# Attention scores in three single PSUM banks, a ring of four banks, and one products set per unit, in a macaron transformer block

## The chip, the core and the metric

The kernel runs on one core of one Trainium2 chip. The metric is the device time of one execution in microseconds; smaller is better. PE is the matmul engine (TensorE), DVE the vector engine, ACT the scalar engine, POOL is GpSimd, and SP issues DMAs. PSUM, into which PE writes, has eight banks of 128 x 512 fp32 here.

## The reference

The input is 8 x 512 tokens of 128 channels. The block runs a feed-forward half, an RWKV-like recurrence, and the same half again:

```python
x = x + 0.5 * ffn(layernorm(x), ...)
x = x + attn(layernorm(x), ...)        # recurrence with decay, per head of 64
x = x + 0.5 * ffn(layernorm(x), ...)

def ffn(x, ...):
    x = x + msa(layernorm(x), w_qkv, w_proj)   # 16 heads of 8
    return x + moe(layernorm(x), ...)          # 8 experts, argmax gate

def msa(x, w_qkv, w_proj):
    attn = softmax(q @ k.T / sqrt(8))          # 512 x 512 per head and batch
    return (attn @ v) @ w_proj
```

The change lies in `msa`, which therefore runs twice.

## The kernel before

`mixer_phase` computes the attention and the routing. It goes through 8 batches of 512 tokens (`b`), each in 4 groups of 4 heads (`g`), each in 4 steps of 128 tokens (`u`). One such step is called a unit here: 16 units per batch, 128 per stage, 256 in all. G = 4b + g numbers the groups.

In a unit PE makes three kinds of matmuls. `score(G + 2, u, h)` (L646 to L655) makes the scores of head h, 128 queries by 512 keys, for the group two ahead; only their row maxima are wanted. DVE takes the maxima in `reduce_pair` (L982 to L987), two heads in one instruction, from the four banks `psS`: a pair of heads has two banks, so two pairs are in flight, and a pair's first score waits (`s_read`) until the pair before the last is read. When all units of a group are reduced, POOL splits the negated maxima into two parts (`split_max`, L526 to L535), PE turns them (`turn_max`), ACT copies them, and SP places them as extra rows beside the queries. `exponent(G, u, n)` (L657 to L661) then makes the scores of the current group transposed, 128 keys by 512 queries, with the maximum subtracted in the matmul; ACT takes exp of them (L933) into `probs`. `pv(unit, part)` (L663 to L675) multiplies the exponentials of the unit before with the values: four heads side by side in four column groups of 32, all into bank 7 (`psO`), in two parts of 256 queries each. The time order of PE is written out: score 0, exponent, score 1, exponent, products part 0, score 2, exponent, score 3, exponent, products part 1 (in unit 1 of a group part 0 comes after the third exponent), and then the side jobs of the unit.

The side jobs (`jobs`, L386 to L412) are the work of neighbouring batches: normalised tokens turned, q, k and v projections of batch b + 2, output projection, second norm, gate and rank of batches b - 1 and b - 2, the turned maxima, and the turned attention output. Their PE results and the exponents share a ring of three banks (`RINGS`), which is handed out in the order of use; a user waits until the one three places before it has been read (`ring_free`). DVE has side work of its own between the reductions, in an order that is also written out: `stats_of`, `norm_both`, `invert`, `add`, `row_stats`, `row_moments`, `halve`, `norm_rows`, `choose`, `places`. Each engine runs its queue in order.

fp32 matmuls (products, projections) appear in the trace as two instructions each; scores and exponents are of another type (fp32r) and appear as one.

Of the kernel before, what the change touches and what calls it, by code (L numbers as in the profile page):

```python
# [10 lines left out]
AX_X = mybir.AxisListType.X  # L11
ds = bass.ds

P = 128
# [283 lines left out]
def mixer_phase(nc, ps, s, x_all, z_all, rows, expert, first_row, xs, qd, kd, load=None):  # L298
    with Phase(nc) as ctx:
# [74 lines left out]
        psS = ps[:, 0:4, :]  # L374
        RINGS, FIRST_RING = 3, 4
# [64 lines left out]
        with nc.Block() as block:  # L440
# [59 lines left out]
            def _(pool):  # L500
# [26 lines left out]
                def split_max(G):  # L527
# [3 lines left out]
                    wait_apart(pool, pool_passed, (s_read, 8 * G + 8), *before)  # L531
# [81 lines left out]
            def _(pe):  # L613
# [32 lines left out]
                def score(G, u, h):  # L646

                    g = G % NG
                    n = 8 * G + 2 * u + h // 2
                    if h % 2 == 0 and n >= 2:  # L650
                        pe.wait_ge(s_read, n - 1)
                    mm = t.matmul(psS[:, h, :], qs[g][score_rows(h), h // 2, u * P:(u + 1) * P],  # L652
                                  ks[g][score_rows(h), h // 2, :], start=True, stop=True)
                    if h % 2:
                        mm.then_inc(s_ready, 1)  # L655
# [7 lines left out]
                def pv(unit, part):  # L663

                    g, u = unit // TPB % NG, unit % TPB
                    if part == 0:
                        pe.wait_ge(e_read, 4 * unit + 4)
                    here = slice(part * T // 2, (part + 1) * T // 2)
                    for h in range(GROUP):
                        last = t.matmul(psO[VW * h:VW * (h + 1), here], vs[g][:, u, h, :], probs[u % 2][:, h, here],  # L670
                                        start=(g % SHARE == 0 and u == 0 and part == 0),
                                        stop=(g % SHARE == SHARE - 1 and u == TPB - 1 and part == 1))
                    if part:
                        last.then_inc(pv_unit, 1)
# [113 lines left out]
                for b, g in steps_in_order:  # L788
                    G = NG * b + g
                    ahead = G + 2 <= LAST  # L790
                    for u in range(TPB):
# [6 lines left out]
                        def values(part):  # L798
                            if u == 1 and part == 0:
                                pe.wait_ge(v_staged, G + 1)  # L800
                                if g % SHARE == 0 and G:
                                    pe.wait_ge(o_kept, shared(b, g))
                            if unit:
                                pv(unit - 1, part)

                        if ahead:
                            score(G + 2, u, 0)
                        exponent(G, u, 0)
                        if ahead:
                            score(G + 2, u, 1)  # L810
                        exponent(G, u, 1)
                        if u != 1:
                            values(0)
                        if ahead:
                            score(G + 2, u, 2)
                        exponent(G, u, 2)
                        if u == 1:
                            values(0)
                        if ahead:
                            score(G + 2, u, 3)  # L820
                        exponent(G, u, 3)
                        values(1)
# [3 lines left out]
                for part in range(2):  # L826
                    pv(TPB * NG * B - 1, part)
# [112 lines left out]
            def _(vec):  # L940
# [41 lines left out]
                def reduce_pair(G, u, pair):  # L982
                    vec.wait_ge(s_ready, 8 * G + 2 * u + pair + 1)
                    if u == 0 and pair == 0 and G >= 2:
                        vec.wait_ge(split_done, G - 1)
                    v.tensor_reduce(maxima[G % 2][:, :, pair, u:u + 1], psS[:, 2 * pair:2 * pair + 2, :], AX_X,  # L986
# [1086 lines left out]
```

## Time and profile before

| what | before |
|---|---|
| median of 3 runs | 1472.13 us (1472.07 to 1477.34) |
| the profiled execution | 1473.18 us, span 1471.4 us |
| PE busy | 1230.9 us (84%) |
| DVE busy | 1042.9 us (71%) |
| ACT busy | 860.7 us (58%) |
| POOL busy | 553.6 us (38%) |
| mean granted PE clock | 0.909 of full speed |
| first attention stage | about 57 to 461 us |
| second attention stage | about 928 to 1330 us |

The rest of the span is the experts' work after each attention stage and the recurrence between them. A busy share of the whole span mixes these stages; what follows reads the attention stages alone. A duration is that of one instruction from start to end; successive instructions of an engine can overlap, so the distance between starts tells what an instruction costs there.

### The profile page before, as it was taken

How to read it: one execution, taken by the hardware profiler on the slowest of the kernel's cores; microseconds unless marked ns; L12 is line 12 of the kernel's file. 1: busy time of each engine (PE TensorE's matmuls, PEld its weight loads, DVE VectorE, ACT ScalarE, POOL GpSimd, SP SyncE). 2: the span in 40 equal slices, each digit the busy share in tenths (PEclk: the TensorE clock that was granted, in tenths of full speed). 3: DMA queues.
4: the chain of work that ended last, by engine and by line, in shares of the span. 5: the costliest groups of instructions: out<-in, count | busy, mean ns of one | idle time of the engine just before them, and what ended most of it. 6: DMA issues, size and time to landing. Idle time of an engine off the chain costs nothing. (4 is left out here: it accounts for less than half of the span.)

```text
span 1471.4 us, 36051 instructions
## 1 busy us (share of the span) xinstructions
PE 1230.9 (84%) x12512; PEld 661.3 (45%) x12513; DVE 1042.9 (71%) x1842; ACT 860.7 (58%) x1742; POOL 553.6 (38%) x797
## 2 busy tenths in 40 slices
PE   2799999999997596398888754999999999993893
PEld 1234444444443596145455442344444444442893
DVE  3889988988992332478788745888898988963232
ACT  2288877778775353444334411588788778881451
POOL 6122324323212354355676536222332431222462
PEclk9599999999999799599999955799999999996896
DMA  4322442222110121100000003122122122100224
GB/s 117 71 74 74 130 121 68 82 71 73 55 36 9 53 67 47 42 2 3 3 2 2 3 1 87 57 75 65 49 82 73 53 81 66 56 15 30 56 66 122
DMA packets 81540, 82.40 MB, mean 56 GB/s; under 512 B 16249, under 2 KB 53724, under 8 KB 81392
## 3 DMA queue, kind: packets, MB, share of 16 engines
q1 hardware_dynamic: 72560, 69.88, 16.7%
q0 software_dynamic: 4608, 8.44, 1.8%
q10 hardware_dynamic: 4224, 2.10, 0.5%
q8 instruction: 94, 1.54, 0.4%
q14 instruction: 54, 0.44, 0.1%
HBM read 50.42 MB, written 29.93 MB: 55 GB/s over the span
## 5 line engine op out<-in xcount | busy, mean ns | idle before, releaser
L986 DVE TENSOR_REDUCE maxima<-ps 128x2 f32<-128x1024 f32 x512 | 616.2, 1222 | 89.8 <-PE ps L652 88.5
L933 ACT ACTIVATE probs<-ps 128x512 f32<-128x512 f32 x1024 | 550.8, 600 | 120.3 <-PE ps L660 109.7
L652 PE MATMUL ps<-k_stack,q_stack 62*128 62x512 f32 x1024 | 390.0, 473 | 39.0 <-DVE maxima L986 21.7
L660 PE MATMUL ps<-q_stack,k_stack 64*128 64x512 f32 x1024 | 396.3, 464 | 4.2 <-ACT q_whole L869 3.4
L670 PE MATMUL ps<-probs,v_stack 128*32 128x256 f32 x4096 | 329.6, 394 | 0.9 <-ACT probs L933 0.4
L652 PEld LDWEIGHTS ps<-k_stack,q_stack 62*128 62x128 f32 x1024 | 160.1, 194 | 235.9 <-issue 138.3
L660 PEld LDWEIGHTS ps<-q_stack,k_stack 64*128 64x128 f32 x1024 | 159.2, 187 | 30.5 <-ACT q_whole L869 8.6
L670 PEld LDWEIGHTS ps<-probs,v_stack 128*32 128x32 f32 x4096 | 81.7, 108 | 166.6 <-issue 148.3
L532 POOL CAST neg_wide<-maxima 128x16 fp32r<-128x16 f32 x64 | 12.6, 196 | 286.7 <-DVE maxima L986 286.7
L1299 POOL DMA_INDIRECT expert_out<-yt,number x80 | 78.3, 979 | 72.4 <-POOL number L1295 44.1
L1276 DVE COPY w_now<-w 128x512 f32 x80 | 34.6, 433 | 80.1 <-issue 42.2
L1234 PE MATMUL ps<-xT,w_now 128*128 128x128 f32 x640 | 89.7, 285 | 0.2
L1241 PE MATMUL ps<-w,hidT 128*128 x640 | 84.7, 276 | 0.0
L1234 PEld LDWEIGHTS ps<-xT,w_now 128*128 128x128 f32 x640 | 80.9, 198 | 3.0 <-issue 2.4
L1257 ACT ACTIVATE xT<-ps,ln_b,ln_w 128x128 f32<-128x128 f32 x80 | 36.6, 457 | 73.1 <-PE ps L1228 73.1
L1241 PEld LDWEIGHTS ps<-w,hidT 128*128 128x128 f32 x640 | 78.2, 193 | 0.1
L558 POOL DMA_INDIRECT sorted<-rows,slot x64 | 63.6, 994 | 37.8 <-issue 20.8
L542 POOL TENSOR_TENSOR rows<-o_rows,inv 128x128 f32<-128x128 f32 x64 | 30.8, 501 | 122.1 <-DVE inv L993 122.1
L1262 ACT ACTIVATE hidT<-ps 128x512 f32<-128x512 f32 x80 | 47.8, 597 | 40.3 <-PE ps L1234 39.8
L1731 POOL TENSOR_TENSOR r_kx<-r_kx,r_k_factor 128x512 f32<-128x512 f32 x48 | 61.6, 1284 | 9.8 <-PE ps L1909 6.4
L1712 POOL TENSOR_TENSOR r_mixed<-r_shift,zT 128x512 f32<-128x512 f32 x40 | 58.7, 1474 | 16.0 <-DVE r_shift L1588 16.0
L1281 DVE COPY yt<-ps 128x128 f32<-128x128 f32 x80 | 23.3, 291 | 48.8 <-PE ps L1241 48.1
(208 smaller groups left out, 1622.7 us busy)
## 6 DMA issues: line engine op xcount, KB each, us to landing
q_stack<-q_split SPq DMA_DIRECT2D x256, 64.0 KB
k_stack<-k_split SPq DMA_DIRECT2D x512, 32.0 KB
q_split<-q_parts SPq DMA_DIRECT2D x16, 512.0 KB, 2.7
k_split<-k_parts SPq DMA_DIRECT2D x16, 512.0 KB, 3.6
xt<-sorted SPq DMA_DIRECT2D x80, 64.5 KB
w<-in_L_ffn_w SPq DMA_DIRECT2D x16, 256.0 KB, 3.0
rows<-expert_out SPq DMA_DIRECT2D x16, 256.0 KB, 4.5
x_all<-in_L_attn_x SPq DMA_DIRECT2D x8, 256.0 KB, 5.1
```

Of the source, the lines that this page charges most:

```text
L558: pool.indirect_dma_start(xs, bass.IndirectOffsetOnAxis(ap=slot[:, i:i + 1], axis=0), rows[:, i, :], None).then_inc(scattered, 16)
L652: mm = t.matmul(psS[:, h, :], qs[g][score_rows(h), h // 2, u * P:(u + 1) * P], ks[g][score_rows(h), h // 2, :], start=True, stop=True)
L660: t.matmul(ring("e", G, u, n), ks[G % NG][half(h), h // 2, u * P:(u + 1) * P], qs[G % NG][half(h), h // 2, :], start=True, stop=True).then ...
L670: last = t.matmul(psO[VW * h:VW * (h + 1), here], vs[g][:, u, h, :], probs[u % 2][:, h, here], start=(g % SHARE == 0 and u == 0 and part = ...
L933: a.activation(probs[u % 2][:, h, :], ring("e", G, u, n), ACT.Exp, scale=float(DK) ** -0.5).then_inc(e_read, 1)
L986: v.tensor_reduce(maxima[G % 2][:, :, pair, u:u + 1], psS[:, 2 * pair:2 * pair + 2, :], AX_X, ALU.max, negate=True).then_inc(s_read, 1)
L1234: last = t.matmul(psH[o][:, c * P:(c + 1) * P], w1_now[o][:, c * P:(c + 1) * P], xT[o][:], start=True, stop=True)
L1241: last = t.matmul(psY[i][:, 0:P], hidT[i][:, c, :], s["w2"][:, ds(second_expert, 1), c, :], start=(c == 0), stop=(c == HC - 1))
L1262: a.activation(hidT[o][:].rearrange("p c t -> p (c t)"), psH[o], ACT.Gelu_apprx_tanh).then_inc(hidT_kept, 1)
L1299: pool.indirect_dma_start(ys, bass.IndirectOffsetOnAxis(ap=number[out_slot][:], axis=0), yt[out_slot][:], None, bounds_check=TOK - 1, oob_ ...
L1712: g.tensor_tensor(mixed[f][:], shift[f % 2][:], x, ALU.add).then_inc(mixed_ready.sem, 1)
L1731: g.tensor_tensor(dst[:].rearrange("p (k m) -> p k m", m=m), src[:].rearrange("p (k m) -> p k m", m=m), k_factor[l][:].rearrange("p n two ...
```

## The change

Scores: one bank per head, three in turn, instead of four banks in two pairs. Each score waits until the score three before it has been read. DVE reduces one head per instruction (`reduce_head`), 1024 instructions of 128x512 instead of 512 of 128x1024. The bank set free goes to the ring, which now has four. The products of a unit are four matmuls over all 512 queries (eight instructions in the trace) after the unit's four scores and four exponents, in place of two sets over 256 queries each. Nothing else is moved.

```diff
--- before.py
+++ after.py
@@ -371,8 +371,9 @@
         scattered, padded = sem("scattered"), sem("padded")
         vector_step = sem("vector_step")
 
-        psS = ps[:, 0:4, :]
-        RINGS, FIRST_RING = 3, 4
+        SCORES = 3
+        psS = ps[:, 0:SCORES, :]
+        RINGS, FIRST_RING = 4, SCORES
         psO = ps[:, 7, :]
         PER_LOAD = 16 * 12
         PLACED = 16 * 2
@@ -528,7 +529,7 @@
 
                     m = maxima[G % 2][:].rearrange("p e h q -> p e (h q)")
                     before = [(rows_turned, G)] if G else []
-                    wait_apart(pool, pool_passed, (s_read, 8 * G + 8), *before)
+                    wait_apart(pool, pool_passed, (s_read, GROUP * TPB * (G + 1)), *before)
                     g_.tensor_copy(neg_parts[:, :, 0, :], m).then_inc(split_step, 1)
                     wait_apart(pool, pool_passed, (split_step, G + 1))
                     g_.tensor_tensor(neg_parts[:, :, 1, :], m, neg_parts[:, :, 0, :].bitcast(F32),
@@ -646,13 +647,11 @@
                 def score(G, u, h):
 
                     g = G % NG
-                    n = 8 * G + 2 * u + h // 2
-                    if h % 2 == 0 and n >= 2:
-                        pe.wait_ge(s_read, n - 1)
-                    mm = t.matmul(psS[:, h, :], qs[g][score_rows(h), h // 2, u * P:(u + 1) * P],
-                                  ks[g][score_rows(h), h // 2, :], start=True, stop=True)
-                    if h % 2:
-                        mm.then_inc(s_ready, 1)
+                    n = GROUP * TPB * G + GROUP * u + h
+                    if n >= SCORES:
+                        pe.wait_ge(s_read, n - SCORES + 1)
+                    t.matmul(psS[:, n % SCORES, :], qs[g][score_rows(h), h // 2, u * P:(u + 1) * P],
+                             ks[g][score_rows(h), h // 2, :], start=True, stop=True).then_inc(s_ready, 1)
 
                 def exponent(G, u, n):
                     h = E_ORDER[n]
@@ -660,18 +659,15 @@
                     t.matmul(ring("e", G, u, n), ks[G % NG][half(h), h // 2, u * P:(u + 1) * P], qs[G % NG][half(h), h // 2, :],
                              start=True, stop=True).then_inc(e_ready, 1)
 
-                def pv(unit, part):
+                def pv(unit):
 
                     g, u = unit // TPB % NG, unit % TPB
-                    if part == 0:
-                        pe.wait_ge(e_read, 4 * unit + 4)
-                    here = slice(part * T // 2, (part + 1) * T // 2)
+                    pe.wait_ge(e_read, 4 * unit + 4)
                     for h in range(GROUP):
-                        last = t.matmul(psO[VW * h:VW * (h + 1), here], vs[g][:, u, h, :], probs[u % 2][:, h, here],
-                                        start=(g % SHARE == 0 and u == 0 and part == 0),
-                                        stop=(g % SHARE == SHARE - 1 and u == TPB - 1 and part == 1))
-                    if part:
-                        last.then_inc(pv_unit, 1)
+                        last = t.matmul(psO[VW * h:VW * (h + 1), :], vs[g][:, u, h, :], probs[u % 2][:, h, :],
+                                        start=(g % SHARE == 0 and u == 0),
+                                        stop=(g % SHARE == SHARE - 1 and u == TPB - 1))
+                    last.then_inc(pv_unit, 1)
 
                 def turn_max(G):
                     pe.wait_ge(split_done, G + 1)
@@ -795,36 +791,20 @@
                                 pe.wait_ge(loaded[(G + 2) % NG], PER_LOAD * ((G + 2) // NG + 1))
                         unit = TPB * G + u
 
-                        def values(part):
-                            if u == 1 and part == 0:
-                                pe.wait_ge(v_staged, G + 1)
-                                if g % SHARE == 0 and G:
-                                    pe.wait_ge(o_kept, shared(b, g))
-                            if unit:
-                                pv(unit - 1, part)
-
-                        if ahead:
-                            score(G + 2, u, 0)
-                        exponent(G, u, 0)
-                        if ahead:
-                            score(G + 2, u, 1)
-                        exponent(G, u, 1)
-                        if u != 1:
-                            values(0)
-                        if ahead:
-                            score(G + 2, u, 2)
-                        exponent(G, u, 2)
+                        for n in range(GROUP):
+                            if ahead:
+                                score(G + 2, u, n)
+                            exponent(G, u, n)
                         if u == 1:
-                            values(0)
-                        if ahead:
-                            score(G + 2, u, 3)
-                        exponent(G, u, 3)
-                        values(1)
+                            pe.wait_ge(v_staged, G + 1)
+                            if g % SHARE == 0 and G:
+                                pe.wait_ge(o_kept, shared(b, g))
+                        if unit:
+                            pv(unit - 1)
                         for kind, j in jobs(b, g, u):
                             job(kind, j)
 
-                for part in range(2):
-                    pv(TPB * NG * B - 1, part)
+                pv(TPB * NG * B - 1)
                 for kind, j in AFTER:
                     job(kind, j)
 
@@ -979,11 +959,12 @@
                     v.tensor_tensor(parts[k][:, 1, :], whole[k][:], parts[k][:, 0, :].bitcast(F32),
                                     ALU.subtract).then_inc(low[k], 1)
 
-                def reduce_pair(G, u, pair):
-                    vec.wait_ge(s_ready, 8 * G + 2 * u + pair + 1)
-                    if u == 0 and pair == 0 and G >= 2:
+                def reduce_head(G, u, h):
+                    n = GROUP * TPB * G + GROUP * u + h
+                    vec.wait_ge(s_ready, n + 1)
+                    if u == 0 and h == 0 and G >= 2:
                         vec.wait_ge(split_done, G - 1)
-                    v.tensor_reduce(maxima[G % 2][:, :, pair, u:u + 1], psS[:, 2 * pair:2 * pair + 2, :], AX_X,
+                    v.tensor_reduce(maxima[G % 2][:, h % 2, h // 2, u:u + 1], psS[:, n % SCORES, :], AX_X,
                                     ALU.max, negate=True).then_inc(s_read, 1)
 
                 def invert(count):
@@ -1097,15 +1078,15 @@
                         low_part(j, k)
                 for G in range(2):
                     for u in range(TPB):
-                        for pair in range(PAIRS):
-                            reduce_pair(G, u, pair)
+                        for h in range(GROUP):
+                            reduce_head(G, u, h)
 
                 for b, g in steps_in_order:
                     G = NG * b + g
                     for u in range(TPB):
                         if G + 2 <= LAST:
-                            for pair in range(PAIRS):
-                                reduce_pair(G + 2, u, pair)
+                            for h in range(GROUP):
+                                reduce_head(G + 2, u, h)
                         if b >= 2 and (g, u) == (0, 0):
                             choose(b - 2)
                         if b + 2 < B and (g, u) == (0, 0):
```

## Rows read from the trace of the kernel before

**Rows 1.** The page: the span, and two groups of its part 5.
```profile
span 1471.4 us, 36051 instructions
...
L986 DVE TENSOR_REDUCE maxima<-ps 128x2 f32<-128x1024 f32 x512 | 616.2, 1222 | 89.8 <-PE ps L652 88.5
...
L670 PE MATMUL ps<-probs,v_stack 128*32 128x256 f32 x4096 | 329.6, 394 | 0.9 <-ACT probs L933 0.4
```

**Rows 2.** Stretches, exponent matmuls (L660) alone: stretch and length, busy (count), clock, DMA.
```profile
263.60:315.80 52.20, 24.60 (x65) 9.84 (x65) 1.00 0.23 68
...
1080.00:1132.20 52.20, 24.57 (x65) 9.85 (x65) 1.00 0.23 68
```

**Rows 3.** Timeline of a unit's half: start, length (us), engine, line, operation; merged where contiguous.
```profile
415.70 0.50 PE L652 MATMUL ps<-k_stack,q_stack 62*128 62x512 f32 x1
...
416.05 0.40 PE L652 MATMUL ps<-k_stack,q_stack 62*128 62x512 f32 x1
416.25 1.08 ACT L933 ACTIVATE probs<-ps 128x512 f32<-128x512 f32 x2 [0.15 <-PE ps L660]
...
416.37 0.64 PE L670 MATMUL ps<-probs,v_stack 128*32 128x256 f32 x8
...
416.94 0.50 PE L652 MATMUL ps<-k_stack,q_stack 62*128 62x512 f32 x1
```

**Rows 4.** Side jobs on PE: timelines, and a group of the lines view (150 to 530).
```profile
236.19 1.16 PE L722 MATMUL ps<-w_proj,yT 128*128 128x128 f32 x8
237.27 0.50 PE L652 MATMUL ps<-k_stack,q_stack 62*128 62x512 f32 x1
...
299.71 1.13 PE L699 MATMUL ps<-hT,w_qkv 128*128 128x512 f32 x2
...
305.98 0.65 PE L730 MATMUL ps<-ident,rows 128*128 128x128 f32 x4
...
309.49 0.33 PE L679 MATMUL ps<-ident,neg_wide 128*128 128x128 f32 x1
...
L722 PE MATMUL ps<-w_proj,yT 128*128 128x128 f32 x56 | 8.1, 288 | 0.7 <-ACT yT L884 0.7
```

**Rows 5.** DVE timeline: a small reduction, two reductions in a row, an addition from PSUM.
```profile
215.01 0.19 DVE L1058 TENSOR_REDUCE best<-logit 128x4 f32<-128x32 f32 x1
...
223.24 2.34 DVE L986 TENSOR_REDUCE maxima<-ps 128x2 f32<-128x1024 f32 x2
225.50 0.59 DVE L972 TENSOR_SCALAR zn<-x_all,moments,scales 128x128 f32<-128x128 f32 x2
...
237.38 0.69 DVE L1018 TENSOR_TENSOR x<-z_all,ps 128x512 f32<-128x512 f32 x1 [0.43 <-PE ps L722]
```

**Rows 6.** Timelines: a reduction waits for scores; a score waits for a reduction.
```profile
234.06 0.40 PE L652 MATMUL ps<-k_stack,q_stack 62*128 62x512 f32 x1
...
234.50 1.23 DVE L986 TENSOR_REDUCE maxima<-ps 128x2 f32<-128x1024 f32 x1 [0.61 <-PE ps L652]
...
99.33 1.23 DVE L986 TENSOR_REDUCE maxima<-ps 128x2 f32<-128x1024 f32 x1
...
100.61 0.50 PE L652 MATMUL ps<-k_stack,q_stack 62*128 62x512 f32 x1
...
101.05 0.63 PE L670 MATMUL ps<-probs,v_stack 128*32 128x256 f32 x7
```

**Rows 7.** DVE timeline: side work between the reductions.
```profile
214.78 0.19 DVE L1055 TENSOR_TENSOR logit<-ps,gate_b 128x32 f32<-128x32 f32 x1 [0.33 <-PE ps L737]
...
216.41 2.34 DVE L986 TENSOR_REDUCE maxima<-ps 128x2 f32<-128x1024 f32 x2
...
222.02 0.34 DVE L993 RECIPROCAL inv<-o_rows 128x32 f32<-128x32 f32 x1
...
251.74 1.11 DVE L1049 TENSOR_SCALAR rows<-x,p_moments,rstd 128x128 f32<-128x128 f32 x4
```

**Rows 8.** Stretches, all engines: length, busy of PE, PEld, DVE, ACT, POOL; clock, DMA.
```profile
760.00:950.00 190.00, 135.33 (x2107) 79.49 (x2107) 138.51 (x237) 61.27 (x149) 100.40 (x98) 0.77 0.10 27
...
150.00:250.00 100.00, 97.42 (x844) 42.81 (x844) 88.40 (x142) 78.51 (x153) 31.66 (x52) 1.00 0.37 109
```

## The prediction

> **What bounds the kernel now.** I read the page first: DVE's one reduction line and the PE lines of the attention stage carry the kernel, and the products are 4096 short instructions [rows 1]. Both attention stages (some 57 to 461 us and 928 to 1330 us) repeat the same batches: the windows table, filtered to the exponent matmuls, holds 64 of them, which is 16 units, in 52.2 us, at full clock [rows 2]. So an average unit is 3.26 us. The timeline of a stretch without side jobs shows what a bare unit is [rows 3]: score pair 0 starts at 415.70, pair 1 at 416.05, half the products at 416.37, and the next scores at 416.94. That is 1.24 us per half and 2.47 per unit, with no idle on PE: two score-and-exponent couples at 0.335 each and 0.57 for a products set, twice. 16 x 2.47 = 39.5. The side jobs add their own length: eight 128-column matmuls cost 1.08 (236.19 to the next score at 237.27), four transposes 0.65 less the 0.07 by which the next start comes ahead of a burst's end, so 0.58, a q or k projection 1.13 - 0.07 = 1.06, the turned maxima 0.33 - 0.07 = 0.26 [rows 4]. One full batch has three of the first kind (3.2), two q/k (2.1), five of transposes (2.9), four maxima and a rank (together about 1.1, the maxima cheaper where they follow other transposes): 9.2. 39.5 + 9.2 = 48.7, which leaves 3.5 us of real waiting per batch. Thus PE is the pace-maker of nearly every unit; DVE, though 1.23 us per half, is just in step with it, and it has a reserve: a reduction whose scores already lie there follows the former after 1.13 (two from 223.24, next operation at 225.50: 2.26 [rows 5]), not 1.23.
>
> **The change part by part.**
>
> *Products in one set.* A set of 256 columns (two rounds of four instructions side by side) takes 0.57 from its first start to the next score [rows 3]. A mean instruction takes 394 ns at 256 columns [rows 1] and 288 at 128 [rows 4]: 0.83 ns per column, so 2 x 256 columns more cost 0.43, and a set 1.00. The other end: from four transposes (0.58) to eight matmuls (1.08), 512 columns more cost 0.50, and a 512-column projection in two instructions 1.06, so 1.07. I take 1.00, because the products load only 32 weight columns per instruction where those two load 128. Two sets were 1.14: PE work per unit goes from 2.47 to 4 x 0.335 + 1.00 = 2.34.
>
> *Reductions one head at a time.* 512 become 1024. From 32 columns (0.19) to 1024 (1.23) the rows give 1.04 ns per column [rows 1, 5], so 512 columns take 0.19 + 0.50 = 0.69; the 128x512 addition out of PSUM also took 0.69 [rows 5]. Back to back with data ready, 1.13 - 0.535 = 0.595. DVE's work for a unit goes from 2.26 (ready) or 2.46 (just in time) to 2.38 or 2.77. Bounds of one reduction: 0.61 (half of 1.23) and 0.74. The Trainium skill speaks against this part: "VectorE: DVE Perf Modes", the section on the TRN2 errata, says that the cost is fixed per instruction, that small tiles pay it each time, and gives (N+151)/0.96 for an fp32 addition, 691 ns at 512. The trace agrees with the 0.69 us of its addition; the sum is the same by either.
>
> *Three single banks, and four scores in a run.* This is the term that decides. Score n may not start before reduction n-3 has ended, PE works in order, and the whole products set now stands behind the unit's fourth score. Take the first score of a unit at 0. It is written at 0.50 (first of a burst, [rows 3]); its reduction starts 0.04 later (score ends 234.06 + 0.40, reduction at 234.50), takes 0.69, and a score starts 0.05 after a reduction's end (99.33 + 1.23 to 100.61) [rows 6]. So the fourth score starts at 0.50 + 0.04 + 0.69 + 0.05 = 1.28 and not at 1.00. After such an idle moment the products started 0.43 after the score (100.61, 101.05 [rows 6]), not 0.335: 1.71. Plus 1.00: the next unit's first score is at 2.71. The reductions meanwhile start at 0.54, 1.13, 1.73, 2.32, and DVE is free at 2.92, 0.32 before the next unit's first reduction (3.24). It is a loop score 0, reduction 0, score 3, products, and neither engine alone is full in it. A bare unit costs 2.705 against 2.475: +0.23. Its ends: 2.53 (reduction 0.61, no refill after idle) and 2.84 (reduction 0.74, set 1.08).
>
> *DVE's side work.* Before, each 1.24 us half had a little slack and two pairs of banks lay between the engines. Now a delay of reduction 0 moves score 3, and so everything, in full, once it exceeds 0.32 plus the PE job of that unit. Batch by batch: the choice of experts waits for the gate matmuls on PE (their end lies 0.07 after the next first score, and 0.04 more pass) and with the statistics behind it takes 1.63 (214.78 to 216.41 [rows 7]), so reduction 0 comes at 1.74 and not 0.54: 1.20. Inversion and places take 1.22 (222.02 [rows 7] to 223.24 [rows 5]), less 0.32 and the rank's 0.34: 0.56. The first norm: 0.51 (0.59 for two, overlapped by 0.08) - 0.32 = 0.19. The addition waits for its projection: 0.11 + 0.69 - 0.54 = 0.26. The row norm: 1.11, of which the next operation overlaps 0.08, less 0.32: 0.71 [rows 7]. Some 0.2 for the rest: 3.1 us in a full batch, against the 3.5 that waits now. The full batch comes to 16 x 2.71 + 9.2 + 3.1 = 55.7 from 52.2.
>
> *Ring of four.* The exponents' banks go from three to four. Four exponents in a run need the bank of the exponent four (or, past a job, three) places back. ACT takes 1.08 for two [rows 3], so about 0.5 per head, 2.0 per unit; it is done with a unit's exponents at about 2.6 of its 2.71 and each bank is free in time, also behind the q and k copies. So the exponents wait for nothing, and I let all of the 3.5 us of old waits go. If the part that comes of ACT's q, k and o copies stayed, half of them, it would be 1.7 a batch, some 20 us in all; the copies (1.2 us) fit before the fourth exponent at 1.28, so I take none. The maxima are split on POOL after the last of 16 reductions instead of 8, a unit and more ahead of their use: nothing. The products' wait for the accumulator (o_kept) now comes 1.7 us after ACT could start its 0.6 us copy, behind at most 1.1 us of q copies: 0.1. No DMA moves: the loads wait for the same exponents.
>
> **Sum.** 240 of 256 units have scores: 240 x 0.23 = +55. New DVE waits: 3.1 in eight full batches, 3.4, 1.3, 0.4 and 1.4 in the two batches each of 6, 1, 0 and 7, which miss some jobs on one engine or both: +38. Old waits gone, by the same residual (3.5 x 8, and 2.7, 2.7, 2.4, 1.0 twice each): -46. The 16 units without scores gain at most 0.15 each while ACT needs 2.0 of them: -2. The 32 first reductions of each stage, DVE-bound: 32 x 0.595 against 16 x 1.13, +1 each, +2. Total +47. The profiled execution spans 1471.4 and took 1473.2; the median of the runs is 1472.1. I add to the median: 1519.
>
> **The rivals.**
> 1. *The engines run ahead of each other and the chain of scores does not bind.* Then a unit is the larger of 2.34 (PE) and 2.38 (DVE, ready step), side work overlaps, and it would be about 16 x 2.38 + 9.2 + 2 = 49.4 a batch, -2.8: about 1432. For it: reductions do follow at 1.13 where scores are ready. Against: it needs the fourth score free at 1.00, so reduction 0 started by 0.26, before score 0 is even written at 0.50. Chance 0.08. This is the one on the other side; it decides if a reduction of one bank ended within 0.45 of its score.
> 2. *The idle is cheap* (no refill, reduction near 0.61): a unit 2.53 or less, +14 and less DVE waiting, with old waits gone -7 or so: 1475 to 1485. Chance 0.08.
> 3. *DVE pays 0.69 every time*: 4 x 0.69 = 2.77 of DVE in each unit, 0.06 more than the loop (240 x 0.06 = +14), and no slack of 0.32 for the side work, which five times a batch costs that much more (1.6 x 15 = +25): 1558. Against: the ready rows [rows 5]. Chance 0.08.
> 4. *The clock falls.* PE now idles about 0.3 in 2.7. The clock was 1.00 in the attention stage with PE busy 97.4 of 100 us, and 0.77 from 760 to 950 us with 135 of 190 us busy [rows 8]. If a tenth of the units ran at 1.2 GHz, PE's 2.34 would at most double: 24 x 2.3 = +55, about 1574. Nine tenths busy is nearer the first row. Chance 0.04. The Trainium skill, "TensorE: Matmul & The Clock Gate", "A second HAM failure mode: psum-queue depth-cycling", says that small pauses between groups of matmuls that cycle through PSUM banks make the clock swing; no wait of the before trace inside the stage did.
>
> **How the numbers follow.** The forecast, 1519, has 0.72, with its own range 1495 to 1545: the loop at 2.60 gives -25, the set at 1.08 and a third of the ring waits give +26. The range leaves out the fast rival and the last part of the clock and DVE rivals and reaches down towards rival 2: 1485 to 1550. About 0.5% (7 us) is what a measurement of this kernel tells from no change. Faster: rival 1, 0.08. Same: part of rival 2, 0.05. Slower: the rest, 0.87.
>
> **What would show it.** Right: reductions of 0.69 from a waited score and steps of 0.60 between ready ones; in a bare unit the fourth score 0.28 late, its releaser DVE, and 2.71 from unit to unit; a products set of 1.00; a full batch of 55 to 56 us; the wait of the scores for the maxima grown from its present share to the largest on PE; exponents hardly waiting for ACT; DVE idle for 0.3 of a bare unit. Wrong: a fourth score that starts at 1.00; DVE without gaps; products that take longer than 1.08; a clock below 1.00 inside the stage.

## The result, and the profile after

The changed kernel takes 1524.35 us (median of 4 runs) where the kernel before took 1473.35 in the same set of runs: 1.034 of it, 95% interval 1.032 to 1.036. It is slower by 51 us; the prediction was 1519. The page of its profile, with the same lines as [rows 1] and two that the scores' own line needs:

```profile
span 1523.3 us, 32465 instructions
...
L967 DVE TENSOR_REDUCE maxima<-ps 128x1 f32<-128x512 f32 x1024 | 633.3, 680 | 115.8 <-PE ps L653 115.8
...
L653 PE MATMUL ps<-k_stack,q_stack 62*128 62x512 f32 x1024 | 395.5, 475 | 128.5 <-DVE maxima L967 108.2
...
L667 PE MATMUL ps<-probs,v_stack 128*32 128x512 f32 x2048 | 278.5, 616 | 1.3 <-ACT probs L913 1.2
```

The scores' line of the kernel before, for comparison:

```profile
L652 PE MATMUL ps<-k_stack,q_stack 62*128 62x512 f32 x1024 | 390.0, 473 | 39.0 <-DVE maxima L986 21.7
```

The doubled reductions cost DVE only 17 us more of busy time (633.3 against 616.2), since most of them follow one another closely. The products cost PE less than before. What grew is a wait: PE idle ahead of a score, ended by a reduction, from 21.7 to 108.2 us. At the same time DVE idles more for scores (115.8 us against 88.5, [rows 1]). Two engines that each wait longer for the other are in a loop, and neither is full.

The timeline of a unit without a side job behind it shows the loop whole (start, length, engine, line):

```profile
383.68 0.49 PE L653 MATMUL ps<-k_stack,q_stack 62*128 62x512 f32 x1
...
384.02 0.62 PE L653 MATMUL ps<-k_stack,q_stack 62*128 62x512 f32 x2
...
384.21 2.48 DVE L967 TENSOR_REDUCE maxima<-ps 128x1 f32<-128x512 f32 x4 [1.31 <-PE ps L653]
...
384.96 0.49 PE L653 MATMUL ps<-k_stack,q_stack 62*128 62x512 f32 x1 [0.32 <-DVE maxima L967]
...
385.38 1.07 PE L667 MATMUL ps<-probs,v_stack 128*32 128x512 f32 x8
...
386.38 0.50 PE L653 MATMUL ps<-k_stack,q_stack 62*128 62x512 f32 x1
```

From the first score: reduction 0 at 0.53, the fourth score at 1.28, released by DVE after 0.32 us of idle PE, the products at 1.70, the next unit at 2.70. In [rows 3] the same work took 2 x 1.24.

The windows table, with the exponent matmuls alone as in [rows 2], gives two full batches (length, busy, clock, DMA):

```profile
273.90:329.40 55.50, 23.45 (x64) 10.64 (x64) 1.00 0.22 64
329.40:386.40 57.00, 23.50 (x65) 10.67 (x65) 0.97 0.21 64
```

A batch takes 55.5 us instead of 52.2, or 57.0; of the eight full ones in both stages four are long. The long ones have a clock of 0.97. That is one stretch in the unit in which DVE's choice of the experts delays reduction 0. Here is that unit twice, first in the batch at full clock, then in the long one:

```profile
280.08 0.50 PE L653 MATMUL ps<-k_stack,q_stack 62*128 62x512 f32 x1 [1.48 <-DVE maxima L967]
...
280.51 1.07 PE L667 MATMUL ps<-probs,v_stack 128*32 128x512 f32 x8
```

```profile
335.55 0.58 PE L653 MATMUL ps<-k_stack,q_stack 62*128 62x512 f32 x1 [1.50 <-DVE maxima L967]
...
336.06 1.94 PE L667 MATMUL ps<-probs,v_stack 128*32 128x512 f32 x8
```

The stretches around the second, all engines (PE, PEld, DVE, ACT and POOL busy, clock, DMA):

```profile
333.09:335.55 2.46, 0.96 (x8) 0.49 (x7) 2.18 (x10) 1.57 (x3) 0.00 (x0) 1.00 0.28 72
335.55:339.19 3.64, 3.64 (x16) 1.32 (x16) 2.65 (x11) 0.70 (x2) 0.87 (x1) 0.54 0.00 0
```

PE waited 1.5 us for the reduction both times; after the second wait the granted clock was 1.2 instead of 2.4 GHz for 3.4 us (0.54 over the stretch), and the products took 1.94 us instead of 1.07. This happened around 5 units of the changed kernel, each time at this wait, and in none of the kernel before past the start of its stages. The fifth time was in a later batch of the second stage, where the wait is 1.12 us. Set against the same units at full clock, each fall cost 1.4 to 1.5 us.

### The profile page after: what moved, and what is told of

Read it like the earlier page. It is cut to its first block and busy times, and to the rows that moved or that the text cites. A ratio compares the mean times of both kernels' runs of the same rounds, so it can differ in the third digit from the quotient of the medians.

```text
span 1523.3 us, 32465 instructions
## 1 busy us (share of the span) xinstructions
PE 1198.3 (79%) x10464; PEld 631.7 (41%) x10465; DVE 1064.2 (70%) x2354; ACT 843.9 (55%) x1742; POOL 552.4 (36%) x797
## 3 DMA queue, kind: packets, MB, share of 16 engines
q8 instruction: 78, 1.28, 0.4%
## 5 line engine op out<-in xcount | busy, mean ns | idle before, releaser
L967 DVE TENSOR_REDUCE maxima<-ps 128x1 f32<-128x512 f32 x1024 | 633.3, 680 | 115.8 <-PE ps L653 115.8
L913 ACT ACTIVATE probs<-ps 128x512 f32<-128x512 f32 x1024 | 534.3, 606 | 130.0 <-PE ps L659 127.7
L653 PE MATMUL ps<-k_stack,q_stack 62*128 62x512 f32 x1024 | 395.5, 475 | 128.5 <-DVE maxima L967 108.2
L659 PE MATMUL ps<-q_stack,k_stack 64*128 64x512 f32 x1024 | 376.6, 457 | 0.7 <-ACT h2T L870 0.4
L653 PEld LDWEIGHTS ps<-k_stack,q_stack 62*128 62x128 f32 x1024 | 181.3, 195 | 357.2 <-DVE maxima L967 268.1
L667 PE MATMUL ps<-probs,v_stack 128*32 128x512 f32 x2048 | 278.5, 616 | 1.3 <-ACT probs L913 1.2
L659 PEld LDWEIGHTS ps<-q_stack,k_stack 64*128 64x128 f32 x1024 | 171.7, 189 | 12.8 <-ACT probs L913 7.0
L667 PEld LDWEIGHTS ps<-probs,v_stack 128*32 128x32 f32 x2048 | 40.9, 108 | 64.6 <-ACT probs L913 42.6
L525 POOL COPY v_stack<-v_all 128x144 f32<-128x144 f32 x64 | 20.4, 325 | 108.3 <-PE ps L667 108.1
```

Of the source, the lines that this page charges most:

```text
L653: t.matmul(psS[:, n % SCORES, :], qs[g][score_rows(h), h // 2, u * P:(u + 1) * P], ks[g][score_rows(h), h // 2, :], start=True, stop=True) ...
L659: t.matmul(ring("e", G, u, n), ks[G % NG][half(h), h // 2, u * P:(u + 1) * P], qs[G % NG][half(h), h // 2, :], start=True, stop=True).then ...
L667: last = t.matmul(psO[VW * h:VW * (h + 1), :], vs[g][:, u, h, :], probs[u % 2][:, h, :], start=(g % SHARE == 0 and u == 0), stop=(g % SHAR ...
L913: a.activation(probs[u % 2][:, h, :], ring("e", G, u, n), ACT.Exp, scale=float(DK) ** -0.5).then_inc(e_read, 1)
L967: v.tensor_reduce(maxima[G % 2][:, h % 2, h // 2, u:u + 1], psS[:, n % SCORES, :], AX_X, ALU.max, negate=True).then_inc(s_read, 1)
```

## The experiments

The theory on test is the loop: a score waits for a reduction three banks back, and with one products set per unit that set lies between some waited-for score and the waiting one. The rival is a plain bound: DVE pays for 1024 reductions and sets the pace. All ratios are to the kernel before, run beside them; each experiment is an edit of the changed kernel unless told otherwise.

**e1, the products in two sets again.** The loop over the parts and `pv(unit, part)` of the kernel before, with three banks, ring of four and single reductions kept:

```diff
-                        for n in range(GROUP):
-                            if ahead:
-                                score(G + 2, u, n)
-                            exponent(G, u, n)
...
+                        exponent(G, u, 1)
+                        if u != 1:
+                            values(0)
...
+                        exponent(G, u, 3)
+                        values(1)
```

> The changed kernel (three single score banks, ring of four, one head per reduction), but with the products in two sets of 256 queries at the places of the kernel before. Loop theory (score 0, reduction 0, score 3, whole set, next score 0): the fourth score now comes up at 0.67 + 0.57 + 0.33 = 1.57 us of the unit, behind the 1.28 at which its bank is free, so it waits for nothing in a bare unit; the bare unit is PE's 2.47 us, a full batch about 52 us, the time about 1467 us (0.99 to 1.00 of before). Rival, DVE pays 0.69 us for each of its 1024 reductions and is the bound: four cost 2.77 us wherever the products stand, the bare unit stays at 2.7 or more and the time at 1520 us or above. If the first is right, the whole loss of the change comes from the products in one set together with three banks, and not from the doubled count of reductions.

1477.96 us, 1.0038 (1.0025 to 1.0051). A bare unit is 2.45 to 2.48 us. A full batch, all engines:

```profile
210.30:263.10 52.80, 49.76 (x445) 21.65 (x441) 47.77 (x108) 41.37 (x81) 17.33 (x28) 1.00 0.31 89
```

So 1024 reductions alone do not make the kernel slower by more than 0.5%, and DVE is no plain bound at 2.7. The expectation was some 10 us too low: a full batch has 4.0 us of waits (52.8 - 39.6 - 9.2) where I had worked out 3.1. The missing 0.9 us is not DVE's. It lies in unit 1 of group 2, where the first half of the products waits until ACT has copied the accumulator, behind its copies of q:

```profile
240.51 0.49 PE L653 MATMUL ps<-k_stack,q_stack 62*128 62x512 f32 x1
...
241.59 0.60 ACT L844 ACTIVATE oT<-ps 128x512 f32<-128x512 f32 x1
...
242.29 0.64 PE L669 MATMUL ps<-probs,v_stack 128*32 128x256 f32 x8 [0.82 <-issue]
```

This half starts at 1.78 us of the unit, in unit 1 of group 1 at 0.89. In the changed kernel the set comes late enough to pay 0.07 of this.

**e2, the ring back at three.**

```diff
-        RINGS, FIRST_RING = 4, SCORES
+        RINGS, FIRST_RING = 3, SCORES
```

> The changed kernel with the ring back at three banks (one bank unused). Theory: the exponents wait for ACT in the same way as the scores for DVE; in a bare unit the fourth exponent's bank is free at 0.50 + 0.05 + 0.60 + 0.05 = 1.20 us, before the fourth score's 1.28, so the bare unit stays at 2.70; in units after q, k, z and h jobs ACT's copies come first and the fourth exponent waits 0.2 to 0.8 us, about 2.3 us per full batch, so about 1524 + 35 = 1560 us. Rival: the fourth ring bank does nothing (ACT has slack everywhere): 1524 us.

1560.86 us, 1.060 (1.058 to 1.063). The sum came out as expected, its parts did not, so the agreement is partly luck. A full batch at full clock takes 56.6 us against 55.5, 1.2 more where I had said 2.3. The eight units at each stage's end, which have no scores and for which I had set nothing, take 24.7 us to the end of their products where the changed kernel takes 20.6. And in the profiled execution the clock fell at 7 waits for the choice of the experts and not at 5. The unit with the longest ring waits is the one behind the q projection; the exponents (L659) and ACT around it:

```profile
255.10 0.49 PE L653 MATMUL ps<-k_stack,q_stack 62*128 62x512 f32 x1
...
255.71 0.59 ACT L849 ACTIVATE q_whole<-ps 128x512 f32<-128x512 f32 x1
256.18 0.61 ACT L825 ACTIVATE oT<-ps 128x512 f32<-128x512 f32 x1
256.35 0.50 PE L659 MATMUL ps<-q_stack,k_stack 64*128 64x512 f32 x1 [0.29 <-ACT q_whole L849]
256.66 2.09 ACT L913 ACTIVATE probs<-ps 128x512 f32<-128x512 f32 x4
...
257.33 0.50 PE L659 MATMUL ps<-q_stack,k_stack 64*128 64x512 f32 x1 [0.24 <-ACT probs L913]
257.76 1.06 PE L667 MATMUL ps<-probs,v_stack 128*32 128x512 f32 x8
```

The third exponent waits for the copy of q, the fourth for the first exp, and the set behind them starts at 2.66 of the unit. This unit takes 4.34 us, with four banks 3.48. Without the fourth ring bank the change would have cost 88 us instead of 51: four exponents in a run need it. Some 5 of the 28 us between the two profiled executions are the clock's, by an estimate that sets the units with a fallen clock against the same units at full clock.

**e3, the set ahead of the fourth score.**

```diff
                         for n in range(GROUP):
+                            if n == GROUP - 1:
...
+                                if unit:
+                                    pv(unit - 1)
                             if ahead:
                                 score(G + 2, u, n)
                             exponent(G, u, n)
...
-                        if unit:
-                            pv(unit - 1)
```

> The changed kernel with the one products set moved ahead of the unit's fourth score and exponent. Loop theory, general form: with three banks and four scores per unit every place of the set lies inside one chain score n, reduction n, score n+3; here it is score 3, its reduction (0.54 + 0.69 + 0.05 = 1.28 us), next unit's score 2, then the set (0.43 + 1.00), then score 3 again: 2.71 us again. So a bare unit of 2.7 us and 1515 to 1530 us. Rival: only the last score of the unit is late because the set stands behind it; with the set ahead of it the wait goes and the unit falls to DVE's 2.4 us: about 1450 us.

1468.80 us, 0.9971 (0.9959 to 0.9983). Neither theory had this: the loop theory said 2.7 us everywhere, and it is 50 us off. Two units of this kernel show why. The first comes after a unit with a k projection; its view starts with its own first score. The second comes after a unit without a job; its view starts with the fourth score of that unit:

```profile
245.50 0.50 PE L653 MATMUL ps<-k_stack,q_stack 62*128 62x512 f32 x1
...
246.41 1.06 PE L667 MATMUL ps<-probs,v_stack 128*32 128x512 f32 x8
247.41 0.50 PE L653 MATMUL ps<-k_stack,q_stack 62*128 62x512 f32 x1
```

```profile
408.86 0.50 PE L653 MATMUL ps<-k_stack,q_stack 62*128 62x512 f32 x1
...
410.14 0.49 PE L653 MATMUL ps<-k_stack,q_stack 62*128 62x512 f32 x1 [0.31 <-DVE maxima L968]
...
410.57 1.07 PE L667 MATMUL ps<-probs,v_stack 128*32 128x512 f32 x8
411.57 0.49 PE L653 MATMUL ps<-k_stack,q_stack 62*128 62x512 f32 x1
```

In the second the fourth score is at 408.86, the third of the next unit 1.28 later at 410.14, released by DVE with 0.31 of idle, the set 0.43 behind, the next fourth score at 411.57: 2.71, the loop as expected. In the first no score waits and the set follows the third couple at once. The job did it. It stood between the waited-for fourth score and the waiting third one, so the 0.28 us of wait were spent working. In the changed kernel the jobs stand behind the set, outside the stretch from score 0 to score 3; there the wait and the job are both paid. The loop costs 2.71 wherever the set stands, but what else lies inside its wait depends on the place.

**e8, the set in the middle.** As e3, with the set after the second exponent instead of the third (but for unit 1 of a group):

```diff
-                            if n == GROUP - 1:
+                            if n == (GROUP - 1 if u == 1 else 2):
```

> As e3_set_early, but the one set stands after the second score and exponent (in unit 1 of a group after the third, as there). Corrected loop theory: with three single banks and one set the chain score n, reduction n, score n+3 costs 1.28 + 0.43 + 1.00 = 2.71 us wherever the set stands, but side jobs that lie between the waited-for and the waiting score are hidden by that wait up to 0.28 us; in the changed kernel the jobs lie behind the set, outside the wait, in e3_set_early inside it. Here they are inside too: bare unit after bare unit 2.70, bare unit after a unit with a job about 2.24 us, about 51.8 us per full batch, 1462 to 1475 us. If instead the place ahead of the last score is special, the time goes back towards 1500 us or more.

1471.23 us, 0.9984 (0.9966 to 1.0001), full batches of 51.7 us, bare units of 2.70 to 2.71 after a bare one and 2.24 after one with a job. The place ahead of the last score is not special.

**e9, the side jobs inside the wait.** The changed kernel with its set at the unit's end, but the jobs, and their places in the ring, between the third exponent and the fourth score:

```diff
-                RING += [("e", NG * b + g, u, n) for n in range(GROUP)] + jobs(b, g, u)
+                exps = [("e", NG * b + g, u, n) for n in range(GROUP)]
+                RING += exps[:GROUP - 1] + jobs(b, g, u) + exps[GROUP - 1:]
@@
                         for n in range(GROUP):
+                            if n == GROUP - 1:
+                                for kind, j in jobs(b, g, u):
+                                    job(kind, j)
                             if ahead:
                                 score(G + 2, u, n)
@@
                             pv(unit - 1)
-                        for kind, j in jobs(b, g, u):
-                            job(kind, j)
```

> The changed kernel with one thing moved: the side jobs of a unit stand between its third and its fourth score on PE (and at that place in the order of the ring) instead of behind the products. Corrected loop theory: the fourth score cannot start before 1.28 us of the unit anyway, 0.38 us after the third couple is done, so the first 0.38 us of a job are free there; a unit with a job costs 2.24 us and the job instead of 2.71 us and the job, in 13 of 16 units, a unit without a job still 2.71 us. A full batch falls from 55.5 us to about 51.5 us and the time to about 1460 us (1452 to 1475), and PE's wait at the experts' choice gets short enough that the clock stays up. Rival: the gain of e3_set_early came from the place of the products set alone, and jobs cost their full length anywhere: 1520 us as for the changed kernel.

1459.72 us, 0.9914 (0.9900 to 0.9929): 65 us below the changed kernel, and faster than the kernel before by an interval clear of one. The unit with the q projection:

```profile
233.64 0.50 PE L654 MATMUL ps<-k_stack,q_stack 62*128 62x512 f32 x1
...
234.54 1.13 PE L696 MATMUL ps<-hT,w_qkv 128*128 128x512 f32 x2
235.60 0.50 PE L654 MATMUL ps<-k_stack,q_stack 62*128 62x512 f32 x1
...
236.03 1.06 PE L668 MATMUL ps<-probs,v_stack 128*32 128x512 f32 x8
237.03 0.50 PE L654 MATMUL ps<-k_stack,q_stack 62*128 62x512 f32 x1
```

No score waits: 3.39 us, where the changed kernel takes 3.93 (and 3.77 in the unit of the k projection). Units without a job are 2.71 as before, a full batch is 51.3 us, and the clock stays at its full level in every batch after the first of a stage. The order of the jobs alone is worth 65 us here, some 7 of them through the clock.

**e4, four single score banks and a ring of three.**

```diff
-        SCORES = 3
+        SCORES = 4
-        RINGS, FIRST_RING = 4, SCORES
+        RINGS, FIRST_RING = 3, SCORES
```

> The changed kernel with four single score banks and a ring of three. Loop theory: a score now waits for the reduction four scores back, a whole unit ago, so the maxima chain no longer binds; the exponents' ring of three makes the same kind of loop with ACT: exponent 0 (0.50), its exp (0.05 + 0.60 + 0.05), exponent 3, then 0.43 + 1.00: 2.63 us per bare unit, and about 2.3 us per batch where ACT's copies come first; scores no longer wait for DVE's side work. About 53.5 us per full batch, 1490 us (1480 to 1505). Rival, DVE-bound reductions: 2.77 us or more per unit, 1525 us or above. Rival, no loop through ACT: 2.34 to 2.40 us per unit, about 1435 us.

1503.85 us, 1.0215 (1.0192 to 1.0238), at the upper edge of the range: a full batch takes 54.5 us and not 53.5, and as in e2 the units without scores take 24.7 us for 20.6. A bare unit:

```profile
267.24 0.50 PE L653 MATMUL ps<-k_stack,q_stack 62*128 62x512 f32 x1
...
268.48 0.50 PE L659 MATMUL ps<-q_stack,k_stack 64*128 64x512 f32 x1
268.91 1.07 PE L667 MATMUL ps<-probs,v_stack 128*32 128x512 f32 x8
269.91 0.50 PE L653 MATMUL ps<-k_stack,q_stack 62*128 62x512 f32 x1
```

It is 2.67 here and 2.64 in others, against 2.63 worked out. The loop now goes through ACT: the fourth exponent is at 1.24, after the first exp. The shortage of one bank has moved from the scores to the exponents, and the unit with it, from 2.71 to 2.64.

**e5 and e6, an extra reduction.** One more `tensor_reduce` over 128 columns per unit, into an unused tile, ahead of the reduction of head 0 (e5, shown) or of head 3 (e6, with `h == 3`):

```diff
                     vec.wait_ge(s_ready, n + 1)
...
+                    if h == 0:
+                        v.tensor_reduce(extra[:, n // GROUP:n // GROUP + 1], psS[:, n % SCORES, 0:P], AX_X, ALU.max)
```

> The changed kernel with one more reduction per unit, over 128 columns of the same bank into an unused tile, between the wait for the unit's first score and its reduction. It costs about 0.13 + 0.06 = 0.19 us of DVE, 256 times. Loop theory: reduction 0 ends 0.18 us later, so the fourth score, the products and the next unit do too, in every one of the 240 units: a bare unit of 2.89 us and 1524 + 44 = about 1568 us. Rival, DVE as a plain bound with what lies in its queue: the same price wherever the extra stands, so the same time as the run that has it ahead of reduction 3.

> The same extra reduction of 128 columns, but between the wait for the unit's fourth score and its reduction. Loop theory: reduction 3 isn't on the chain score 0, reduction 0, score 3, products; DVE is free at 3.11 instead of 2.92 us, still before the next unit's first score at 3.24, so a bare unit stays at 2.70 us. Only three to four units per batch in which DVE's side work already decides pay the 0.19 us: about 1524 + 9 = 1533 us. Rival, DVE as a plain bound: the same as with the extra ahead of reduction 0.

e5 took 1594.82 us, 1.081 (1.077 to 1.086); e6 1545.25 us, 1.049 (1.046 to 1.053). A bare unit of e5, PE and then DVE:

```profile
273.75 0.50 PE L654 MATMUL ps<-k_stack,q_stack 62*128 62x512 f32 x1
...
275.22 0.50 PE L654 MATMUL ps<-k_stack,q_stack 62*128 62x512 f32 x1 [0.50 <-DVE maxima L970]
...
276.65 0.50 PE L654 MATMUL ps<-k_stack,q_stack 62*128 62x512 f32 x1
...
274.28 0.29 DVE L969 TENSOR_REDUCE extra<-ps 128x1 f32<-128x128 f32 x1 [0.47 <-PE ps L654]
274.49 2.47 DVE L970 TENSOR_REDUCE maxima<-ps 128x1 f32<-128x512 f32 x4
```

and the same unit of e6:

```profile
265.22 0.50 PE L654 MATMUL ps<-k_stack,q_stack 62*128 62x512 f32 x1
...
266.50 0.50 PE L654 MATMUL ps<-k_stack,q_stack 62*128 62x512 f32 x1 [0.31 <-DVE maxima L970]
...
267.93 0.50 PE L654 MATMUL ps<-k_stack,q_stack 62*128 62x512 f32 x1
```

The same 0.2 us of DVE work makes a bare unit 2.90 us in one place and leaves it at 2.71 in the other. A plain bound cannot tell these apart. Both came out above what I expected, e5 by 27 us and e6 by 12. In the profiled executions the half clock covers some 96 us of the two stages past their first units in e5 and 38 in e6, against 17 in the changed kernel and none in the one before. By an estimate from the same units at either clock this cost 32 us in e5 and 13 in e6, against 7 in the changed kernel. So the clock explains nearly all of the 27 us of e5, but only 5 or 6 of the 12 of e6. Another 3 of those are the extra reductions ahead of the stages (22.5 us from the first score to the first unit, against 21.1); the rest I did not find.

**e7, pairs of banks and one set.** The kernel before, with the one set after the second exponent (after the third in unit 1). `values` holds the waits of unit 1 and the whole `pv`:

```diff
-                    if part == 0:
-                        pe.wait_ge(e_read, 4 * unit + 4)
-                    here = slice(part * T // 2, (part + 1) * T // 2)
+                    pe.wait_ge(e_read, 4 * unit + 4)
@@
+                        for n in range(GROUP):
+                            if ahead:
+                                score(G + 2, u, n)
+                            exponent(G, u, n)
+                            if n == (2 if u == 1 else 1):
+                                values()
```

> The kernel before (two pairs of score banks, ring of three, 512 reductions of two heads) with the products of a unit in one set after its second exponent (after its third in unit 1 of a group). The set saves 0.14 us of PE per unit (1.00 for 2 x 0.57). Theory: the chains are score 2, its pair's reduction, the next unit's pair and two units later again, about 2.42 to 2.45 us per unit, and exponent 2, its exp, next unit's exponent 1, 1.20 us against 1.0 us of PE in bare units only; side jobs lie inside both waits. About 51 us per full batch, 1450 to 1465 us. Rival, one set is bad in itself (a long stretch in which PE feeds neither DVE nor ACT): 1490 us or above.

1486.48 us, 1.0096 (1.0067 to 1.0124): a miss, and nearer the rival. A full batch is 52.4 us against 52.2 before the edit, though PE has 0.14 us less to do per unit. The rest of the 13 us lies in the batches with fewer jobs (the seventh of a stage 49.4 us against 47.7) and in the eight units without scores at each stage's end (24.7 us against 22.8). The waits view from 160 to 360 us gives the waits of the scores' weight loads (PEld) for the maxima, here and in the kernel before:

```profile
PEld ps L652 <- DVE maxima L971: 31.4, 46, 0.8
```

```profile
PEld ps L652 <- DVE maxima L986: 15.8, 33, 0.8
```

They doubled; PE itself, which the loads run ahead of, idled 8.6 us for them against 3.2. I had worked out the chains for bare units and let jobs hide the rest; where a job stands outside a wait it hides nothing, as e3 taught. Which chain costs how much in each unit of e7 I did not separate, so the cause of this miss stays open. The rival as it was put, that one set is bad in itself, does not hold in general: e3, e8 and e9 have one set too and are no slower than the kernel before.

**e10, the set early but late where the accumulator is copied.** e3 with the set last in unit 1 of groups 0 and 2:

```diff
+                        late = u == 1 and g % SHARE == 0
-                            if n == GROUP - 1:
+                            if n == GROUP - 1 and not late:
@@
+                        if late:
+                            values()
```

> e3_set_early, but in the units that wait for the copy of the accumulator (unit 1 of groups 0 and 2) the set stands last, as in the changed kernel. There e3_set_early takes 3.90 us in group 2 where the changed kernel takes 3.48 us, since the set is ready before ACT has made the copy. Theory: 0.4 us per batch is saved in group 2, and in group 0 PE waits there for DVE anyway, so 0 to 0.4 us either way: about 5 us less than e3_set_early, 0.993 to 0.995 of the kernel before. Rival: the later set only moves the wait to the next unit: 0.997 as e3_set_early.

1481.22 us, 1.0066 (1.0050 to 1.0083): wrong in sign. Group 2 gained as expected, 3.90 to 3.47 us. In group 0 the unit went from 3.59 to 4.58, of which the next ones gave back 0.8. A full batch at full clock is 51.6 us, 0.2 less than in e3, so the places of the set would have been a small gain. But the clock fell five times, for some 24 us of the two stages against none in e3, at an estimated 10 us of the 12 between the two: four times at the wait for the experts' choice (1.5 us), and once in unit 1 of group 2, where PE had waited only 0.86 us:

```profile
1269.56 0.50 PE L653 MATMUL ps<-k_stack,q_stack 62*128 62x512 f32 x1 [0.86 <-DVE maxima L974]
...
1269.99 1.91 PE L667 MATMUL ps<-probs,v_stack 128*32 128x512 f32 x8
```

## Why the prediction was right

**The loop term** was the decision and held to 0.01 us: 0.53, 1.28, 1.70 and 2.70 in the trace against 0.54, 1.28, 1.71 and 2.71. Each link was a number of [rows 3, 5, 6]. The reduction of 512 columns takes 0.69 from a waited score and 0.68 otherwise, with steps of 0.60 (0.595 predicted), and the set 1.00. e5 and e6 show that the chain through reduction 0, and not DVE's load, sets the unit.

**DVE's side work** held in sum: 55.5 against 55.7 us per full batch. By unit: the one after the choice of the experts takes 4.58 (4.61 worked out: 2.71 + 1.20 + 0.70 for its two jobs, see [rows 7]), the one after the row norm 4.00 (2.71 + 0.71 + 0.58). The rank took 0.21 and not 0.34 of PE, and as it hides that much less of the places on DVE, these cost 0.68 instead of 0.56.

**The ring** held: exponents hardly wait, the unit behind q is 3.48 for 4.04 before. e2 shows that this took the fourth bank. The products wait 0.07 for the copy of the accumulator, 0.1 predicted. The term for the units without scores was too small: the eight of a stage take 20.6 us to the end of their products for 22.8 before, so the 16 gained 4.5 us in all, not 2.

**Old waits all gone** held by the batches: in a full one the set starts at 1.70 or 1.71 of the unit in 10 of 16 units, later only behind DVE's side work in 5, and by the 0.07 in the last.

**The clock** was the rival with 0.04, as a matter of a tenth of the units. It came true in small: 5 falls, about 7 us. The step at fault is the sentence that nine tenths busy is near enough to the full clock; a mean over units says nothing of the one in which PE waits 1.5 us. I had that wait in the sum (1.20 + 0.28) and did not ask what it would trigger.

**The rest.** From the first unit to the end of the last products the stages grew by 22.5 and 26.8 us, 49.2 in all before rounding, clock included. The span grew by 51.9. Of the 2.7 us outside, 0.9 lie in the first reductions of each stage, as predicted; the rest, 0.8, one profile each can't tell from scatter. The total of +47 is 4 us short of the measured +51. It had nothing for the clock's 7 us, and the units without scores gave back 2.5 us more than it said.

**A size that did not matter:** the third couple follows the second after 0.24 and not 0.335, so PE's own work in a unit is 2.24 and not 2.34. It hides behind the wait in the changed kernel, but e3, e8 and e9 rest on it.

The rival on the other side (1432) fell as it was argued to: reduction 0 ended 0.73 us after its score was written, and 0.45 was needed. The rival by which DVE pays 0.69 each time fell to the steps of 0.60, e1 and e6.

## What to carry to other kernels

When a producer uses n buffers more than n times per round, look for its longest instruction run between a use and the use n later. Here the run of products always lay inside such a chain "fill, drain, refill" with three banks for four uses: add the chain up from the trace's latencies before trusting busy shares, since it can set the pace with both engines idle a tenth of the time. Moving the run as a whole did not shorten the chain (e3, e8); splitting it in two did (e1). Other work moved into the wait is free as far as the wait is long: e9 gained 65 us by moving side jobs a few instructions ahead and turned the slower kernel into one 0.9% faster than the kernel before. When a reduction is split for finer hand-over, count the buffers in rounds of the consumer, not in bytes: three single banks for four heads held less in flight than two pairs.

## What the runs showed of the hardware

In the changed kernel PE waits for the choice of the experts in 12 batches: 1.5 us in the 8 full ones and 1.1 in 4 others. The granted clock fell to 1.2 GHz for 3.4 us at 4 of the 8 and 1 of the 4, in full batches with PE busy for 47.5 of 55.4 us. With waits longer by 0.2 us (e5) it fell at 11 of 12 and stayed low for up to 10.2 us. The length of the one wait does not decide alone. With waits of the same 1.5 and 1.1 us the clock fell at 7 of 12 in e2, and at 6 of 12 in e6, there mostly for 6.8 us. Eight waits of 1.14 to 1.17 us in e7, and waits of up to 0.95 us in e1, e3, e8 and e9, were followed by no fall, but one of 0.86 us in e10 was. What else decides stays open. The Trainium skill, "TensorE: Matmul & The Clock Gate", "HAM oscillation — how this bites in real kernels", warns of such falls when PE waits for a DMA's data and of paying for them again in each round; the rows agree in part: the falls come back from batch to batch, though not in every one, and at waits shorter than its example's 3 to 5 us.
